# Second edge stage of a graph network: key layout, turned one-hot, shared weighing, loop of six

**Profiler page.** How to read it: one execution, slowest core, us unless ns; L and a number is a source line. 1 busy time by engine, 2 the same in 40 slices (tenths; PEclk the granted TensorE clock), 3 DMA queues, 4 the chain that set the end, 5 groups by cost and what they waited for, 6 DMA issues and landing times. The chain is left out here.

```text
span 4548.4 us, 111459 instructions
## 1 busy us (share of the span) xinstructions
PE 3652.2 (80%) x25101; PEld 2925.8 (64%) x25102; DVE 3274.2 (72%) x10265; ACT 2774.8 (61%) x8575; POOL 2409.4 (53%) x2565
## 2 busy tenths in 40 slices
PE   4967777777777777778968888888889888888797
PEld 3545555565555555556657777677767776767797
DVE  7766666666666666665558888788888888877675
ACT  3744554555545555544447877787878787877454
POOL 3645444444444544434445555555556565555576
PEclk8978888888888888889979999899989998988999
DMA  4967666666666666647767777777777777777564
GB/s 132 257 216 212 195 193 190 200 195 191 192 186 197 195 194 194 185 145 253 251 194 204 206 203 206 199 206 205 204 202 214 202 209 199 205 199 177 186 210 143
DMA packets 608812, 903.49 MB, mean 199 GB/s; under 512 B 210507, under 2 KB 421718, under 8 KB 608211
## 3 DMA queue, kind: packets, MB, share of 16 engines
q0 software_dynamic: 165200, 569.86, 41.1%
q1 hardware_dynamic: 443523, 332.66, 26.8%
HBM read 728.74 MB, written 175.82 MB: 199 GB/s over the span
## 5 line engine op out<-in xcount | busy, mean ns | idle before, releaser
L913 POOL DMA_INDIRECT kv<-kv_table,rec x832 | 835.1, 1004 | 867.8 <-DVE msg L1050 587.3
L1583 POOL DMA_INDIRECT kv1c<-kv_table,rec x912 | 892.6, 979 | 445.0 <-issue 242.1
L1628 ACT ACTIVATE wv<-kv1c,wv 128x64 f32<-128x64 f32 x3648 | 904.0, 334 | 16.0
L951 ACT ACTIVATE gates<-gates_p 128x512 f32<-128x512 f32 x832 | 455.7, 595 | 707.5 <-remote 406.0
L1691 DVE CUSTOM_DVE_ANT_0 masked_scores<-score_p,far 126x384 f32<-126x384 f32 x1216 | 604.6, 553 | 224.5 <-PE score_p L1764 106.2
L1093 PE MATMUL qe_p<-q_blk,hotT 124*128 124x256 f32 x1664 | 297.9, 330 | 381.8 <-issue 143.2
L1783 PE MATMUL sum_p<-wv,hot 128*126 128x260 f32 x1824 | 575.9, 460 | 2.3 <-ACT wv L1628 2.3
L1093 PEld LDWEIGHTS qe_p<-q_blk,hotT 124*128 124x128 f32 x1664 | 252.2, 221 | 445.7 <-issue 308.1
L1748 PE MATMUL qe_p<-qrel,hotT 126*128 126x256 f32 x1824 | 483.8, 404 | 23.6 <-ACT hotT L1613 18.4
L1748 PEld LDWEIGHTS qe_p<-qrel,hotT 126*128 126x128 f32 x1824 | 383.6, 211 | 95.3 <-ACT hotT L1613 18.9
L1773 PEld LDWEIGHTS peak_p<-peak,hotT 126*128 126x128 f32 x1824 | 234.9, 197 | 318.2 <-issue 176.4
(11 more groups left out here) (280 smaller groups left out, 7542.8 us busy)
## 6 DMA issues: line engine op xcount, KB each, us to landing
key<-segment_keys SPq DMA_DIRECT2D x304, 192.0 KB
q_blk<-q_table SPq DMA_DIRECT2D x208, 256.5 KB
acc_table<-acc SPq DMA_DIRECT2D x304, 130.0 KB
qrel<-q_by_relation SPq DMA_DIRECT2D x304, 128.0 KB
feat<-in_edge_feat_t SPq DMA_DIRECT2D x208, 128.0 KB
agg_and_x_plus_h<-total SPq DMA_DIRECT2D x208, 128.0 KB
kv1c<-kv_table,rec POOLq DMA_INDIRECT x912
kv<-kv_table,rec POOLq DMA_INDIRECT x832
```

What stands on the lines that cost most here:

```text
L913: pool.indirect_dma_start(kv[it.slot(AHEAD)][:, t, :], None, c["kv0_d"], bass.IndirectOffsetOnAxis(ap=rec[k][:, t, 0:1].bitcast(I32), axis ...
L951: act.activation(gates[k][:, t, :], gates_p[t][:], ACT.Silu).then_inc(gates_ready, 1)
L1583: pool.indirect_dma_start(kv[k][:, t, :], None, c["kv1_d"], bass.IndirectOffsetOnAxis(ap=rec[k][:, t, 0:1].bitcast(I32), axis=0)).then_inc ...
L1628: ins = act.activation(wv[k][:, t, h, 0:DK], kv[s][:, t, D + h * DK:D + (h + 1) * DK], ACT.Copy, scale=wv[k][:, t, h, DK:DK + 1])
```

**Starting point.**

- time, median of three runs: 4555.47 us (4545.04 to 4580.06)
- time of the profiled execution: 4550.21 us
- its span: 4548.4 us
- PE / DVE / ACT / POOL busy, share of the span: 80% / 72% / 61% / 53%
- granted TensorE clock, mean: 0.893
- DMA: 903.49 MB, 199 GB/s mean

**Reference program.**

```python
seg = edge_dst * r + edge_type
att = (q[edge_dst] * k_rel[edge_type, edge_src]).sum(-1) * rel_pri[edge_type] / sqrt(dk)
amax = segment_max(att, seg)
ex = exp(att - amax[seg])
denom = segment_sum(ex, seg)
hsum = segment_sum((ex / denom[seg])[:, :, None] * v_rel[edge_type, edge_src], seg)
```

**Change tried.** In the second edge stage the loop is unrolled six times in place of eight, and all its rings of buffers have six places (`U1`) or two. The keys lie in memory as five rows, row r holding the keys of edges r, r + 3, r + 6, ...; a chunk loads three neighbouring rows, which start at a row and a column computed ahead per block. The record of an edge has three fields in place of four. The one-hot `hot`, which VectorE made from the records, is now `hotT` turned by TensorE and copied from PSUM by ScalarE. VectorE weighs the last third of the values, ScalarE the other two. The tile `old` is gone; its sum is formed anew in each of its two uses. Loads wait for `drop` six chunks back and not for `acc` eight chunks back; stores have a lag of nine in place of seven.

```diff
-U = 8
+U, U1 = 8, 6
+THIRD = -(-EP // (3 * P)) * P
-        rec_d = dram("edge_records", [EP, 4])
-        key_d = dram("segment_keys", [1, EP])
+        rec_d = dram("edge_records", [EP, 3])
+        key_d = dram("segment_keys_by_third", [2 * T1 - 1, THIRD])
...
+                sp.dma_start(ends_in[:], w0["ends"].rearrange("a (p w) -> p a w", p=P)).then_inc(ends_loaded, 16)
...
-                link(dve.scalar_tensor_tensor(key[:], dst, float(RELS), kind, ALU.mult, ALU.add))
-                dve.tensor_copy(rec_out[:, :, 2], key[:])
+                dve.wait_ge(ends_loaded, 16)
+                dve.scalar_tensor_tensor(key[:], ends_in[:, 0, :], float(RELS), ends_in[:, 1, :], ALU.mult,
+                                         ALU.add).then_inc(key_ready, 1)
...
 # edges_1, SyncE
                     sp.reg_load((first, n), c["runs1"][0:1, ds(b, 1), 0:2])
+                    sp.reg_load((third, column), c["runs1"][0:1, ds(b, 1), 2:4])
+                    sp.reg_mul(at, k_in, P)
+                    sp.reg_add(at, at, column)
+                    keys = sp.snap(at, min_val=0, max_val=THIRD - P)
+                    phase = sp.snap(third, min_val=0, max_val=T1 - 1)
-                    wait(sp, acc_ready, it, U)
+                    wait(sp, drop_ready, it, U1)
-                    sp.dma_start(key[k][:], c["key_d"][:, ds(edge, CH1)].to_broadcast([P, CH1])
+                    sp.dma_start(key[k][:], c["key_d"][ds(phase, T1), ds(keys, P)].rearrange("(o t) p -> o t p", o=1).to_broadcast([P, T1, P])
+                    sp.reg_mov(used_ago[k], used[k])
-                run_chunks(sp, steps, ((0, load), (7, store)))
+                run_chunks(sp, steps, ((0, load), (9, store)), U1)
 # GpSimd
-                run_chunks(pool, steps, ((5, fade_acc), (0, gather)))
+                run_chunks(pool, steps, ((5, fade_acc), (0, gather)), U1)
 # ScalarE
-                    act.activation(far[k][:], key[s][0:SEG].rearrange("s (p t) -> s t p", t=T1), ACT.Abs,
+                    act.activation(far[k][:], key[s][0:SEG], ACT.Abs,
                                    bias=par[s][0:SEG, 0:1], scale=BIG).then_inc(far_ready, 1)
...
-                    for t in range(T1):
+                    for t in range(T1 - 1):
                         for h in range(HEADS):
                             ins = act.activation(wv[k][:, t, h, 0:DK], kv[s][:, t, D + h * DK:D + (h + 1) * DK],
                                                  ACT.Copy, scale=wv[k][:, t, h, DK:DK + 1])
...
                 def scoreT_out(it):
                     wait(act, score_turned, it)
+                    wait(act, hot_turned, it if it.i is steps and it.off == -1 else it.prev(-1))
                     wait(act, spread_ready, it, 2)
...
+                def hot_out(it):
+                    wait(act, hot_turned, it)
+                    wait(act, summed, it, U1)
+                    act.copy(hot[it.slot(U1)][:], hot_p).then_inc(hot_ready, 1)
-                run_chunks(act, steps, ((4, weights), (4, weigh), (2, scoreT_out), (0, distances), (0, transposed_hot),
-                                        (4, fades)))
+                run_chunks(act, steps, ((4, weights), (4, weigh), (2, scoreT_out), (0, distances), (0, transposed_hot),
+                                        (1, hot_out), (4, fades)), U1)
 # VectorE
-                def one_hot(it):
...
-                                             par[s][:, 1:2], rec[s][:, :, 2:3].to_broadcast([P, T1, SEG]),
-                                             ALU.add, ALU.is_equal).then_inc(hot_ready, 1)
-                def old_peak(it):
...
+                    dve.scalar_tensor_tensor(peak[s][:], peak[it.prev().slot(U1)][:], par[s][0:SEG, 2:3], top[s][:],
+                                             ALU.add, ALU.max).then_inc(peak_ready, 1)
...
+                    dve.scalar_tensor_tensor(drop[s][:], peak[it.prev().slot(U1)][:], par[s][0:SEG, 2:3], peak[s][:],
+                                             ALU.add, ALU.subtract).then_inc(drop_ready, 1)
...
+                def weigh_last(it):
+                    k, s = it.slot(2), it.slot(U1)
+                    wait(dve, weight_ready, it)
+                    t = T1 - 1
+                    dve.tensor_tensor(wv[k][:, t, :, 0:DK], kv[s][:, t, D:2 * D].rearrange("p (h e) -> p h e", e=DK),
+                                      wv[k][:, t, :, DK:DK + 1].to_broadcast([P, HEADS, DK]),
+                                      ALU.mult).then_inc(last_wv_ready, 1)
-                run_chunks(dve, steps, ((2, q_times_k), (3, old_peak), (4, below_peak), (2, scores), (4, cap),
-                                        (3, maxima), (5, add_acc), (3, new_peak), (0, one_hot), (3, peak_drop)))
+                run_chunks(dve, steps, ((2, q_times_k), (4, below_peak), (2, scores), (4, cap), (3, maxima),
+                                        (4, weigh_last), (3, new_peak), (5, add_acc), (3, peak_drop)), U1)
 # TensorE
+                def turn_hot(it):
+                    k = it.slot(U1)
+                    wait(pe, hotT_ready, it)
+                    for t in range(T1):
+                        ins = pe.transpose(hot_p[:, t, :], hotT[k][:, t, :], c["ident"][0:SEG, 0:SEG])
+                    ins.then_inc(hot_turned, 1)
...
                 def turn_scores(it):
                     wait(pe, score_ready, it)
                     wait(pe, scoreT_ready, it, 1)
+                    wait(pe, hot_ready, it)
...
-                run_chunks(pe, steps, ((5, sum_values), (1, q_of_edges), (2, turn_scores), (3, peaks_of_edges),
-                                       (2, spread)))
+                run_chunks(pe, steps, ((5, sum_values), (1, q_of_edges), (2, turn_scores), (1, turn_hot), (3, peaks_of_edges),
+                                       (2, spread)), U1)
```

More of the change, by code:

```diff
@@ L60 @@
 NOBODY = 1 << 13
+assert MINI == T1 + 1 and MINIS < 1 << 15 and THIRD * (2 * T1 - 1) % P == 0
 assert SUBS <= RANGE_ROWS * SUB_COLS and REAL_PARTS * PER_PART == E
@@ L137, in chunk_steps, with run_chunks @@
     return eng.value_load(spare[0:1, 0:1], min_val=0, max_val=1 << 20) + MIN_STEPS
-def run_chunks(eng, steps, stages):
+def run_chunks(eng, steps, stages, unroll):
     most = max(lag for lag, _ in stages)
-    for s in range(2 * U):
+    for s in range(2 * unroll):
         for lag, f in stages:
             if s >= lag:
-                f(Item(s // U, s % U - lag, U))
+                f(Item(s // unroll, s % unroll - lag, unroll))
     with eng.Fori(2, steps) as i:
-        for u in range(U):
+        for u in range(unroll):
             for lag, f in stages:
-                f(Item(i, u - lag, U))
+                f(Item(i, u - lag, unroll))
     for e in range(most):
@@ L153, in run_chunks @@
             if e < lag:
-                f(Item(steps, e - lag, U))
+                f(Item(steps, e - lag, unroll))
 def halves(ap):
@@ L231, in prepare @@
         rec_in = sb("rec_in", [P, PER_PART, 4], I32)
-        rec_out = sb("rec_out", [P, PER_PART, 4])
-        key = sb("key", [P, PER_PART])
+        rec_out = sb("rec_out", [P, PER_PART, 3])
+        KEYS = (2 * T1 - 1) * THIRD // P
+        ends_in = sb("ends_in", [P, 2, KEYS], I32)
+        thirds = sb("thirds", [1, 4, SUBS], I32)
+        key = sb("key", [P, KEYS])
         clip = sb("clip", [P, PER_PART])
@@ L292, in prepare @@
         link_sem = sem("prep_chain")
+        ends_loaded, key_ready = sem("ends_loaded"), sem("key_ready")
         with nc.Block() as block:
@@ L313, in _ @@
                 sp.dma_start(c["rec_d"].rearrange("(p t) f -> p t f", p=P), rec_out[:]).then_inc(stored, 16)
-                sp.dma_start(c["key_d"].rearrange("o (p t) -> (o p) t", p=P), key[:]).then_inc(stored, 16)
+                sp.wait_ge(key_ready, 1)
+                sp.dma_start(c["key_d"].rearrange("r j -> (r j)").rearrange("(p w) -> p w", p=P), key[:]).then_inc(stored, 16)
                 sp.wait_ge(who_ready, 2)
@@ L377, in _ @@
                 dve.memset(c["minus_big"][:], -BIG)
-                for table, fill in ((c["lo0"], MINIS), (c["lo1"], MINIS), (c["n0"], 1), (c["n1"], 1)):
+                for table, fill in ((c["lo0"], MINIS), (c["lo1"], MINIS), (c["n0"], 1), (c["n1"], 1),
+                                    (c["third1"], MINI * MINIS % T1), (c["at1"], MINI * MINIS // T1)):
                     link(dve.memset(table, fill))
@@ L493, in _ @@
                 dve.tensor_copy(c["lo1"][:, 0:SUBS], lo_f[:, of_subs])
+                f = lo_f[:, of_subs]
+                g, left, more, whole = (thirds[:, j, :] for j in range(4))
+                link(dve.tensor_scalar(g, f, 341.0, None, ALU.mult))
+                link(dve.tensor_scalar(g, g, 10, None, ALU.arith_shift_right))
+                link(dve.scalar_tensor_tensor(left, g, -3.0, f, ALU.mult, ALU.add))
+                link(dve.tensor_scalar(more, left, 11.0, None, ALU.mult))
+                link(dve.tensor_scalar(more, more, 5, None, ALU.arith_shift_right))
```

(95 more changed lines are left out.)

88 lines of the change are left out of this document (43 added, 45 removed).

**Forecast.** The prediction took a ring of engine waits over two chunks to bound the second edge stage; 0.35 to 0.5 us off each of 304 chunks, 105 to 150 us, less 5 us for preparation, gave 4440 us, range 4350 to 4570 us.

**Outcome.** The edit cost 3.0% of the run time.

The changed kernel takes 4696.93 us (median of ten runs, 4681.99 to 4725.51); the kernel before, beside it, 4560.07 us. The ratio is 1.0297, 95% interval 1.0273 to 1.0322: 3% slower. The profiled execution took 4679.22 us and its span is 4677.4 us.

What follows compares the result with a forecast made beforehand.

Steps and rivals of the forecast that it cites:

- a ring of waits over two chunks: Second edge stage: ScalarE, TensorE and VectorE waiting on each other over two chunks set the pace, 6.15 us per chunk.
- The savings: Second edge stage: four of twelve ScalarE weighings leave, about 1.0 us per two chunks; in sum 0.35 to 0.5 us per chunk.
- the moved weighing: Weighing of 256 columns that goes to VectorE: about 0.41 us, while the accumulator's addition leaves the same place.
- the distances: ScalarE's pass over the keys, 820 ns before with strides: may save 0.2 us, at a rough contiguous price of 607 ns.
- three transposes: Additional TensorE work per chunk for the turned one-hot: at most 274 ns each, on 5.2 us of work.
- the copied one-hot: ScalarE's copy of the turned one-hot: a new cost of about 0.6 us.
- a longer preparation: Longer preparation in the changed kernel: some 5 us allowed, taken off the gain.
- TensorE's limit near 5.8 us: Second edge stage: with three more transposes on 5.2 us of work per chunk, TensorE may become the limit near 5.8 us.
- The other side: SyncE's DMA queue may run near the pace; 0.5 us more per chunk gives about 4700 us; slower by over 1%: 0.23.

**Why the prediction was wrong.**

**The main cause of the measured outcome.** Forecast were 4440 us, measured 4696.93 us. SyncE's queue, which issues the loads and stores of every chunk, paced the second edge stage before the change and after it, and the change put a second register load and more address arithmetic per chunk on it. With the key load left in three pieces but read from a fixed place, so that this register work was gone, the kernel took 4507.72 us against 4696.93 us with it. The kernel before, given nothing but a second load of two registers per chunk, went from 4562.08 to 4652.02 us. In the changed kernel's trace that load has a median of 472 ns, and the time from the store to the next load grew by 0.65 us in the mean; a chunk became longer by as much in the same stretch (6.14 to 6.79 us), and by 0.56 us over the whole stage (6.19 to 6.75 us).

**The pace.** The prediction took the pace from a ring of waits over two chunks through ScalarE, TensorE and VectorE, because VectorE's idle time stood ahead of the maxima (each segment's largest score) and was put down mostly to TensorE's spread scores (92.9 of 180.5 us in 1,600). That was the step that failed. The row was true as a place and wrong as a cause: with one register load more on SyncE and no engine's work changed, that idle time grew from 180.5 to 288.6 us; in the changed kernel without its key arithmetic on SyncE it was 133.7 us, and with one transfer less as well it fell to 7.5 us. A ring in which every engine waits for the next shows where the slack gathers, not who sets the pace.

**The savings.** The prediction took 0.35 to 0.5 us per chunk off that ring. The prices of the instructions held: the moved weighing 422 ns for an estimated 410, the distances 614 for about 607 ns, three transposes 0.49 us for at most 0.82; the copied one-hot was cheaper, 455 for 600 ns. But they brought no time. With the keys laid out and loaded as before and all the other changes kept, a chunk took 6.21 us, as before (6.19 us), and the kernel 4533.99 us, 0.6% faster and not 3%. Even that is about what a term gives that the prediction left out: it counted 304 chunks on both sides, but a loop of six rounds the stage up to 300, and four chunks are 25 us. With SyncE's key arithmetic and the load of the constants both gone a chunk took 5.56 us and the kernel 4339.05 us, a pace like the predicted one (6.15 less 0.35 to 0.5 us). How much of that the savings gave isn't shown: the kernel before wasn't run with its queue relieved in the same way. The 5 us allowed for a longer preparation aren't seen either: the stage began at 2316.1 us before and at 2299.1 us after, and at 2315.1 and 2329.1 us in two kernels with the preparation of after.

**TensorE's limit near 5.8 us.** The prediction said that three more transposes on TensorE's 5.2 us of work might make it the limit near 5.8 us; by its own bound of 274 ns each it should have been 6.0. It wasn't met: with the queue relieved in that way TensorE, transposes and all, was busy 1,496 of 1,600 us, 5.2 us in a chunk of 5.56 us, at a granted clock of 1.00. The 5.2 us of the prediction were taken at a mean granted clock of 0.90. At 94% busy TensorE may be the next limit there; no run tried that.

**The other side.** The strongest way to a slower kernel was named: that the queue on SyncE waits for engines only 14.4 us in 1,600 while gathers wait for its loads, and that 0.5 us more per chunk would give about 4700 us. It came out within 4 us of that, outside the range, which ended at 4570 us. That it came so close is in part luck: the chunk grew by 0.56 us and not 0.5, and four chunks fewer gave 25 us back. Slower by over 1% was given 0.23 where the evidence in hand deserved more: a queue that hardly ever waits is as good a candidate for the pace as an engine that is hardly ever idle. It gave two reasons, a key load in three pieces for one and more register work, and the first was wrong. The three pieces cost nothing that shows: with the keys read in one piece and the register work kept, the kernel took 4709.00 us. The register work accounts for all of the loss, and it had a price in the trace of before, which the prediction didn't use: the one register load per chunk that was there had a median of 484 ns. In the Trainium skill, the page "DMA: Bandwidth & Descriptors", section "Latency and other measured facts", gives such a load a floor of about 600 ns; the traces of before and after show less, 472 to 487 ns in the median, but the same order.

**Where a rule would have misled.** The Trainium skill's "Perfetto Trace Analysis", section "What DMA-bound means", knows an issuing queue by a track that is solid with DMA slices. This queue paced the stage with five issues of at most 0.41 us in a step of the changed kernel, under 2 us in a step of 7.9 us; the rest is register work and stalls. What told was that it had no waits. The pauses between its instructions say the same: over 0.76 us there were nine in 1,600 us before, one after, and 98 with the key arithmetic and the constants' load gone.

**What stays open.** How a late load reaches the wait ahead of the maxima wasn't followed link by link. The idle time directly ahead of the distances and of the products with the keys, which need the loads and the gathers first, is small (10.5 and 48.5 us in 1,600). Much of the wait is put down to "remote" after and to a load of `q_table` before, but in the trace each of these waits (77 and 21) ended with the semaphore of TensorE's spread scores, in the median 2.4 and 2.2 us behind the modelled end of the last spread matmul; what held it back isn't shown. That the queue sets the pace is shown by the runs, not by that chain. How the 0.63 us that a fixed place saved per chunk splits between the second load, the column arithmetic and the key load's own address wasn't tried in the changed kernel itself. And where the constants' load was left out, the granted clock rose from 0.94 to 1.00 with it; no run parts what the shorter queue gave from what the clock gave.

**What to carry to other kernels.**

Before counting what a change takes off the engines, look at the queue that issues the loop's transfers: sum the time from issue to issue over one step, and look for its waits. If it has next to none, suspect that it sets the pace, however idle the view by engine makes it look and wherever the engines' waits pile up. One register load more on it is a cheap test: here it added 0.37 us per chunk for its 0.52. While the queue sets the pace, dynamic addresses, register loads and small transfers in the loop cost most of their time, and savings on the engines need not show: here they didn't.

**What the runs showed of the hardware that was not expected.**

The register instruction ahead of the new load on SyncE has a median of 51 ns but takes up to 727 ns; moves, semaphore waits already met and issues show the same 0.7 us at times. Of the register operations and semaphore waits that end a step of the changed kernel, some 14 to 24% were followed by the next instruction only after more than 0.6 us. Pauses of 0.68 to 0.76 us between two of SyncE's instructions alone add up to 272 us in 1,600 before and 230 us after. What stops the queue there no run here shows.

Leaving out a transfer of 12 bytes per partition, 1.5 KB in all, gave 0.53 us per chunk where the queue was the limit (6.09 to 5.56 us, with the clock's rise in it); its bytes are under 0.5% of the 450 KB and more that SyncE's queue moves per chunk.

The granted clock followed the waits: 0.91 in the stretch from 2400 to 4000 us before, 0.89 after, 0.94 with the keys from a fixed place, 1.00 with the constants' load gone too; PE was idle 216, 227, 166 and 104 us of these 1,600.
